# Attention block on one core: maxima units of 320 and 448 keys instead of 384 and 384

### Which function is being tuned?

```python
xn = (xg - mean) * rsqrt(var + 1e-5)            # 32 groups of channels
xn = xn * gn_w[None, :, None] + gn_b[None, :, None]
qkv = einsum('oc,bct->bot', qkv_w, xn) + qkv_b
q, k, v = split(qkv.reshape(b * 8, 192, T), 3, axis=1)
weight = softmax(einsum('bct,bcs->bts', q * scale, k * scale), axis=-1)
a = einsum('bts,bcs->bct', weight, v).reshape(b, 512, T)
out = xn + einsum('oc,bct->bot', proj_w, a) + proj_b
```

### What was edited?

Units stay 128 queries by 6 per row of keys, but their lengths alternate: even ones, which are the first of a group, take 320 keys, odd ones, behind the scores, 448. Two of them cover 768 keys as before. The tile `maxima` and every wait keep their form.

```diff
+    UNIT_KEYS = (320, 448)
...
+        def unit_keys(kc):
+            start = kc // 2 * sum(UNIT_KEYS) + kc % 2 * UNIT_KEYS[0]
+            return slice(start, start + UNIT_KEYS[kc % 2])
...
                 for e in range(2):
-                    last = mm(aux_banks[:, e, 0:N], q_hi[head(e), qt * 128:(qt + 1) * 128],
-                              k_hi[p % 2][head(e), chunk(kc)], start=True, stop=True)
+                    last = mm(aux_banks[:, e, 0:UNIT_KEYS[kc % 2]], q_hi[head(e), qt * 128:(qt + 1) * 128],
+                              k_hi[p % 2][head(e), unit_keys(kc)], start=True, stop=True)
...
-                v.tensor_reduce(maxima[:, :, qt, kc], aux_banks[:, :, 0:N], AX.X, ALU.max).then_inc(aux_done, 1)
+                v.tensor_reduce(maxima[:, :, qt, kc], aux_banks[:, :, 0:UNIT_KEYS[kc % 2]], AX.X, ALU.max)\
+                    .then_inc(aux_done, 1)
```

### What does the profiler show before the change?

One profiled execution on the slowest core, in us unless ns is written; L12 is line 12 of the kernel. 1 busy time (PEld: TensorE's weight loads), 2 busy tenths in 40 slices (PEclk: granted clock), 3 DMA queues, 4 the chain that ended last, 5 costly groups with the idle time before them and its releaser, 6 DMA issues.

```text
span 4144.8 us, 84924 instructions
## 1 busy us (share of the span) xinstructions
PE 3943.0 (95%) x31730; PEld 2474.6 (60%) x31730; DVE 2378.5 (57%) x3077; ACT 2352.5 (57%) x3255; POOL 2994.2 (72%) x1639
## 2 busy tenths in 40 slices
PE   6999999989899999998989999999998999999997
PEld 4565565656656556565665655656567565656656
DVE  4556556575455565656545656556654556555553
ACT  2555555565455555556545555555654555555563
POOL 0878777776387777777737777777773888888793
PEclk9999999999999999999999999999999999999999
DMA  2000000130400000012040000001204000000004
GB/s 73 15 19 24 15 21 24 38 89 18 146 19 15 24 20 19 21 42 86 18 146 19 18 21 21 18 21 48 79 20 147 18 21 21 15 23 19 15 22 141
DMA packets 133752, 165.88 MB, mean 40 GB/s; under 512 B 61648, under 2 KB 110800, under 8 KB 132816
## 3 DMA queue, kind: packets, MB, share of 16 engines
q1 hardware_dynamic: 133328, 160.26, 12.6%
HBM read 122.17 MB, written 38.04 MB: 39 GB/s over the span
## 4 chain that ended last, share of the span: by engine, by line
PE 83%; DVE 6%; issue 5%; DMA 2%; POOL 2%; ACT 1%; SPq 0%; DVEq 0%; POOLq 0%; ACTq 0%
PE oacc L575 24%; PE scores L555 19%; PE aux_banks L515 13%; PE pool_bank L493 12%; PE pool_bank L505 6%; PE scores L551 3%; DVE maxima L870 3%; PE scores L654 2%; POOL denom L1082 2%; PE pool_bank L532 1%; DMA att_in<-att 1%; DMA out<-probs 1%; DVE recip L951 1%; PE scores L493 1%; DVE probs L1017 0%
## 5 line engine op out<-in xcount | busy, mean ns | idle before, releaser
L1082 POOL TENSOR_TENSOR denom<-denom,probs 128x768 f32<-128x768 f32 x1536 | 2818.9, 1835 | 651.0 <-ACT probs L759 561.2
L870 DVE TENSOR_REDUCE maxima<-aux_banks 128x2 f32<-128x768 f32 x1728 | 1655.7, 958 | 1321.9 <-PE aux_banks L515 1298.1
L759 ACT ACTIVATE probs<-scores 128x768 f32<-128x768 f32 x1728 | 1346.2, 810 | 1221.5 <-PE scores L555 1219.4
L575 PE MATMUL oacc<-probs,vals 128*64 128x384 f32 x6912 | 1281.0, 492 | 0.0
L515 PE MATMUL aux_banks<-k_hi,q_hi 64*128 64x384 f32 x3456 | 763.6, 438 | 111.9 <-DVE maxima L870 108.1
L515 PEld LDWEIGHTS aux_banks<-k_hi,q_hi 64*128 64x128 f32 x3456 | 323.8, 184 | 772.6 <-issue 455.8
L575 PEld LDWEIGHTS oacc<-probs,vals 128*64 128x64 f32 x6912 | 470.1, 137 | 507.4 <-issue 479.6
L772 ACT ACTIVATE scores<-seeds 128x768 f32<-128x768 f32 x864 | 701.0, 811 | 4.3 <-DMA out<-probs 4.3
L555 PE MATMUL scores<-q_hi,k_hi 64*128 64x384 f32 x3456 | 588.8, 336 | 24.3 <-ACT scores L772 24.2
L555 PE MATMUL scores<-q_lo,k_hi 64*128 64x384 f32 x3456 | 589.9, 336 | 0.0
L555 PE MATMUL scores<-q_hi,k_lo 64*128 64x384 f32 x3456 | 586.9, 334 | 0.0
(11 more groups left out here) (90 smaller groups left out, 1686.5 us busy)
## 6 DMA issues: line engine op xcount, KB each, us to landing
seeds<-neg_rows SPq DMA_DIRECT2D x96, 384.0 KB, 3.5
xtile<-x SPq DMA_DIRECT2D x72, 384.0 KB, 3.2
att<-o_norm SPq DMA_DIRECT2D x96, 192.0 KB, 3.6
att_in<-att SPq DMA_DIRECT2D x24, 768.0 KB, 6.2
probs<-x SPq DMA_DIRECT2D x24, 768.0 KB, 4.6
out<-probs SPq DMA_DIRECT2D x24, 768.0 KB, 5.2
neg_rows<-neg_cols SPq DMA_DIRECT2D x384, 0.8 KB
xn<-x SPq DMA_DIRECT2D x4, 1152.0 KB, 8.7
```

Of the source, the lines that this page charges most:

```text
L575: ins = mm(oacc[head(e), 0:N], vals[p % 2][:, kt, head(e)], prob(s)[:, e * N:(e + 1) * N], start=(kt == 0), stop=(kt == KT - 1))
L759: a(prob(s).rearrange("p (h n) -> p h n", n=N), scores[:, s % 2, :, 0:N], ACT.Exp, scale=SCALE).then_inc(probs_ready, 1)
L870: v.tensor_reduce(maxima[:, :, qt, kc], aux_banks[:, :, 0:N], AX.X, ALU.max).then_inc(aux_done, 1)
L1082: gp.tensor_tensor(acc, acc, prob(s), ALU.add).then_inc(added, 1)
```

### What were the times without the change?

| what | value |
|---|---|
| time, median of 3 runs | 4150.08 us (4149.77 to 4151.28) |
| profiled execution, its time and span | 4146.57 us, 4144.8 us |
| TensorE busy | 3943.0 us, 95%; 83% of the chain that ended last |
| VectorE, ScalarE busy | 2378.5 us (57%), 2352.5 us (57%) |
| GpSimd busy | 2994.2 us (72%), the addition L1082 1835 ns each, x1536 |
| VectorE reduction of a unit, L870 | 958 ns each, x1728 |
| TensorE clock granted, mean | 0.988 of full speed |
| weight loads of `aux_banks` waiting for L870 | 269.2 us, 636 times |
| the same loads waiting for nothing shown ("issue") | 455.8 us, 755 times |

### What happened to the run time?

The edit saved 1.7% of the run time.

| | before | after |
|---|---|---|
| median, us | 4150.15 (4149.77 to 4151.28) | 4080.82 (4078.93 to 4082.77) |
| profiled span, us | 4144.8 | 4081.0 |

The ratio is 0.9833, 95% interval 0.9815 to 0.985: 69 us faster. The time lies 11 us above the point forecast of 4070 and inside the range of 4048 to 4110.

What follows compares the result with a forecast made beforehand. TensorE was taken to bound the stream, busy for 95% of the span; 814 groups gaining 0.10 us each take 81 us off 4150, giving a forecast of 4070 us, between 4048 and 4110.

Steps and rivals of the forecast that it cites:

- The wait costs about 0.10 us a group, not its whole 0.16: Second maxima unit's weight load, waiting for VectorE's front reduction: the wait of 0.16 us costs TensorE about 0.10 a group.
- Nearly the whole 0.10 is gained: Front unit of 320 keys: release comes 1.34 us after the front load, not 1.50; scores reach 1.31, so nearly 0.10 gained.
- leaves it about 0.1 us: Groups with no product behind the second reduction: it grows 0.13 us, leaving about 0.1 of 0.37 before the next unit's load.
- 814 x 0.10 = 81 us: Whole stream: 864 groups less some 50 at the very end paced by GpSimd's additions, 0.10 us each, 81 us off 4150.
- some 50 of them: Groups at the very end: GpSimd's additions, 2 of 1.835 us against TensorE's 3.3, set the pace and the gain is lost.
- The slower rival at 4190 us: Longer second reduction delays the next front unit 0.1 us in half the groups, front gain absent: 4190 us; chance slower 0.04.

### Why was the prediction right in the mechanism, and its gain some 11 us too large?

**The main cause.** TensorE sets the time, and once in each group of two steps it waited for VectorE's reduction of the front maxima unit before it could load the second unit's weights. Shortening that reduction from 0.96 to 0.82 us moves its end ahead of the moment at which TensorE wants to load, so the load hides behind the scores. The stretch of a group falls from 1.87 to 1.77 us. With only the reduction cut to 320 keys and all matmuls left at 384, the kernel took 4083.19 us against 4147.5 for the kernel before; with only the matmuls changed and both reductions at 384 keys it took 4148.22. The reduction's length makes the gain, the matmuls' shape none.

**"The wait costs about 0.10 us a group, not its whole 0.16": right.** Only the weight load that was not ahead is lost: from the front unit's load to the work behind the second unit it fell from 1.87 to 1.77 us in one group followed through both traces. Over the 576 groups of the first three pairs in which nothing else holds VectorE, the mean gain is 0.094. The second unit's load was put at 1.34 us after the front load and came at 1.33. The Trainium skill, in TensorE: Matmul & The Clock Gate, Architectural detail, says that TensorE's queue can pull a weight load ahead of matmuls in flight. The trace agrees: in the changed kernel the load began at 1973.93, while the last scores matmuls (from 1973.90, 0.34 us) were still in flight, and its own matmuls at 1974.08; in the kernel before, load and matmuls both began at 2007.97.

**"Nearly the whole 0.10 is gained": right, and it is a ceiling.** Units of 256 and 512 keys, whose front reduction takes 0.69 us, brought the same stretch to 1.76 us, no further, and the kernel took 4087.84 us.

**The longer second reduction "leaves it about 0.1 us" ahead of the next front unit: right in sign, too small in size.** The room was 0.37 us and the reduction grew by 0.13, which by the prediction's own figures leaves 0.24; the trace shows 0.23. With the second reduction kept at 384 keys nothing measurable came back (4083.19 us against 4080.82 with 448, taken in two sets of runs whose kernels before took 4147.5 and 4150.15).

**"814 x 0.10 = 81 us": the term that missed.** The profiled spans differ by 63.8 us and the medians by 69. The number of groups that gain in full was too high, by two kinds. The first is every ninth group, in which VectorE normalises a finished block ahead of the front reduction: the 72 of the first three pairs gained 0.058 us on the mean. In the first three batches, where that multiplication takes about 1.9 us and VectorE comes late, it was 0.046; in the last batch, where it mostly takes 0.56 us, it was 0.093. The multiplication is not the whole reason, as with GpSimd's additions cut to half their columns it took 0.56 us and these groups of the first three batches still gained 0.03 only; what else holds them was not isolated. The second kind are the groups that GpSimd slows. They were sought at the very end alone, some 50 of them. Those did gain nothing (0.3 us in 54), but the 162 groups of the other three last pairs of heads gained 7.7 us instead of 16. With the additions cut to half, the last pairs gained 15.2 us from the change instead of 8.0, so 7 us of the shortfall are GpSimd's. Three more microseconds were lost in the stages between batches, where TensorE's clock stood at its lower level for 6.8 us longer; with the short additions it was 0.8, and their cause was not isolated.

**The slower rival at 4190 us** needed the longer second reduction to hold up the next front unit in half of the groups. From the second group on, that unit's load came at least 0.23 us after the reduction's end, so it did not happen.

### What carries over to other kernels?

When a wait ends just behind the moment at which TensorE would load weights, what it costs is the part of the load that is no longer hidden, and the cure need only move the release by that much: here 320 and 448 keys in place of twice 384, which costs no work. A wider split, 256 and 512, brought a group nothing more, and the kernel was 7 us slower with it. Where two pieces of work share a buffer, give the shorter one to the side with less work over it to hide its release. Before multiplying a gain by the number of groups, go through each kind of group, and take out those that another engine paces or in which the engine that gives the release comes late.

### What did the runs show of the hardware that was not expected?

VectorE's multiplication that normalises a block, with both inputs in SBUF, does not run beside a GpSimd addition. In the first pairs of the kernel before, VectorE, GpSimd and the second unit's load that waited in the end:

```profile
1586.58 3.72 POOL L1082 TENSOR_TENSOR denom<-denom,probs 128x768 f32<-128x768 f32 x2 [0.23 <-ACT probs L759]
...
1588.78 1.94 DVE L957 TENSOR_TENSOR o_norm<-o_raw,recip 128x384 f32<-128x384 f32 x1 [0.22 <-DVE recip L951]
...
1590.64 0.94 DVE L870 TENSOR_REDUCE maxima<-aux_banks 128x2 f32<-128x768 f32 x1
...
1591.63 0.19 PEld L515 LDWEIGHTS aux_banks<-k_hi,q_hi 64*128 64x128 f32 x2 [1.04 <-DVE maxima L870]
```

The additions end at 1590.30 and the multiplication at 1590.72, 0.42 us later. Of the 96 multiplications of the kernel before 72 began during an addition, and all of these ended 0.41 to 0.43 us after one; the 24 that met none took 0.56 us. Shortest, median and longest, in the kernel before and in the same kernel with GpSimd's additions cut to half their columns:

```profile
L957 DVE TENSOR_TENSOR o_norm<-o_raw,recip x96: 557/1945/1971, 164.1 to 4089.4; 128x384 f32<-128x384 f32 x96
```

```profile
L957 DVE TENSOR_TENSOR o_norm<-o_raw,recip x96: 557/559/1092, 164.8 to 3965.2; 128x384 f32<-128x384 f32 x96
```

Their sum fell from 141 to 57 us. Reductions of `aux_banks`, which read PSUM, kept 896 to 964 ns throughout. The Trainium skill, in SBUF — State Buffer, Who interferes with whom, says that a VectorE instruction with two SBUF inputs contends with a GpSimd instruction that reads SBUF, and that the order of issue decides which of the two blocks. The trace agrees where the addition came first: 72 of 72.

This reached TensorE: with the short additions the kernel before took 4019.98 us instead of 4149.68. The time by which TensorE's second units started late, beyond the usual 0.175 us after the last scores matmul, fell from 107.9 to 24.5 us in all, in 83 and 74 groups. But the multiplication is only one of the ways. Of the 125.9 us between the two spans, 60.8 lie in every ninth group of the first three pairs, all of it in the first three batches; in the last batch, where the multiplication met an addition in only one block of the kernel before, these groups gained nothing. The last pairs gave 39.1 us. The ends of the batches gave 25.8, where in the kernel before TensorE waited for GpSimd's last additions themselves:

```profile
PE pool_bank L532 <- POOL denom L1082: 27.2, 6, 12.0
```

The mean granted clock was 0.994 with the short additions and 0.988 without; TensorE stood at its lower level for 55 us less. How much of the 130 us came by way of the clock was not isolated. GpSimd is busy for 72% of the span and held 2% of the chain that ended last, and yet 130 us hung on the length of its additions, nearly twice what the change brought.
